# Decoder layer on one core: a new order of the work behind the cross attention, idle transposes on TensorE, and two jobs of piece 0 on GpSimd

**Profile.** How to read it: one execution, slowest core, us unless ns; L and a number is a source line. 1 busy time by engine, 2 the same in 40 slices (tenths; PEclk the granted TensorE clock), 3 DMA queues, 4 the chain that set the end, 5 groups by cost and what they waited for, 6 DMA issues and landing times.

```text
span 300.5 us, 7217 instructions
## 1 busy us (share of the span) xinstructions
PE 252.7 (84%) x2702; PEld 175.7 (58%) x2702; DVE 182.5 (61%) x475; ACT 123.4 (41%) x271; POOL 130.9 (44%) x194
## 2 busy tenths in 40 slices
PE   4799998958999898998787979999999999960940
PEld 4655477837788787776543655666666556530520
DVE  1599458656687889994557422544444777750790
ACT  2412259674655665875243222333333333300041
POOL 8900003571000217777567300555555555552690
PEclk9999999995899999999799998999999999995795
DMA  7999996600000002259512143354444443104941
GB/s 220 336 342 348 350 212 113 205 1 2 2 4 2 2 4 73 91 151 308 159 55 89 70 114 100 110 158 132 132 123 134 134 131 108 45 2 135 349 163 53
DMA packets 37410, 39.54 MB, mean 132 GB/s; under 512 B 5076, under 2 KB 35200, under 8 KB 37377
## 3 DMA queue, kind: packets, MB, share of 16 engines
q1 hardware_dynamic: 33536, 30.66, 35.9%
q0 software_dynamic: 3840, 8.43, 8.0%
HBM read 27.49 MB, written 13.68 MB: 137 GB/s over the span
## 4 chain that ended last, share of the span: by engine, by line
PE 59%; DVE 23%; issue 6%; DMA 4%; ACT 2%; SPq 2%; POOL 1%; DVEq 0%; POOLq 0%
PE psum L770 14%; PE psum L788 6%; PE psum L700 4%; PE psum L523 4%; DVE negmax L993 4%; PE psum L752 4%; DVE region_w L997 3%; PE psum L668 3%; PE psum L571 2%; PE psum L597 2%; PE psum L686 2%; PE psum L720 2%; DMA region_q<-in_ctx_dram 2%; PE psum L650 2%; PE psum L780 2%
## 5 line engine op out<-in xcount | busy, mean ns | idle before, releaser
L1406 POOL DMA_INDIRECT routed_rows<-region_w,dest x48 | 47.9, 998 | 56.0 <-DVE region_w L1095 48.6
L770 PE MATMUL psum<-big,region_o 128*64 x192 | 48.2, 396 | 0.4 <-ACT region_o L1271 0.4
L1376 POOL DMA_INDIRECT sorted_rows<-region_v,row_i x32 | 31.7, 989 | 10.1 <-issue 7.2
L770 PEld LDWEIGHTS psum<-big,region_o 128*64 128x64 f32 x192 | 25.0, 140 | 15.6 <-issue 5.6
L1271 ACT ACTIVATE region_o<-psum,nw 128x256 f32<-128x256 f32 x48 | 20.0, 470 | 33.4 <-PE psum L752 33.4
L1083 DVE TENSOR_TENSOR region_w<-psum,region_w 128x256 f32<-128x256 f32 x24 | 10.2, 424 | 38.7 <-ACT region_w L1276 38.7
L772 PE MATMUL psum<-big,region_o 128*64 128x256 f32 x128 | 32.7, 401 | 0.0
L1140 ACT ACTIVATE region_w<-psum 128x512 f32<-128x512 f32 x35 | 19.4, 599 | 17.7 <-PE psum L686 14.8
L788 PE MATMUL psum<-big,region_o 128*64 x96 | 24.9, 382 | 1.3 <-DVE region_o L1086 1.2
L993 DVE TENSOR_REDUCE negmax<-psum 128x16 f32<-128x1024 f32 x16 | 19.5, 1216 | 10.4 <-PE psum L668 10.4
L1172 ACT ACTIVATE res<-res,shift,scales 128x256 f32<-128x256 f32 x24 | 13.7, 593 | 24.6 <-DVE shift L921 24.5
(11 more groups left out here) (206 smaller groups left out, 592.4 us busy)
## 6 DMA issues: line engine op xcount, KB each, us to landing
big<-in_L_ffn_w_dram SPq DMA_DIRECT2D x3, 2560.0 KB, 20.1
region_q<-sorted_rows SPq DMA_DIRECT2D x64, 64.5 KB
big<-routed_rows SPq DMA_DIRECT2D x8, 512.0 KB, 7.7
big<-in_L_ffn_w_dram SPq DMA_DIRECT2D x3, 768.0 KB, 8.1
sorted_rows<-fill SPq DMA_DIRECT2D x1, 2064.0 KB, 26.4
region_q<-sorted_rows SPq DMA_DIRECT2D x16, 129.0 KB
big<-in_L_ffn_w_dram SPq DMA_DIRECT2D x3, 512.0 KB, 5.4
res<-in_x_dram SPq DMA_DIRECT2D x2, 512.0 KB, 4.7
```

Source lines behind the costliest of these rows:

```text
L770: mm(gu[0:HT, n * GU:(n + 1) * GU], xT_b[:, c, n * P:n * P + HT], big[:, c * GU:][:, bass.ds(at[n], GU)], start=(c == 0), stop=(c == KC - ...
L1376: g.indirect_dma_start(sorted_rows[:, :], bass.IndirectOffsetOnAxis(ap=row_i[:, t, k:k + 1], axis=0), send[:, t, k, :], None).then_inc(sor ...
L1406: g.indirect_dma_start(routed_rows[:, :], bass.IndirectOffsetOnAxis(ap=dest[:, slot, n:n + 1], axis=0), y_e[slot][:, n, :], None, bounds_c ...
```

**Old kernel.**

- time before, median of 3 runs: 302.54 us (301.14 to 305.76)
- profiled execution, own time: 302.26 us
- profiled execution, span: 300.5 us
- mean granted TensorE clock: 0.941
- busy: PE / DVE / ACT / POOL: 252.7 / 182.5 / 123.4 / 130.9 us

**Task.**

```python
def _L0_attn_ref(x, Wq, Wk, Wv, Wo):
    q, k, v = (einsum('bsd,ed->bse', x, W) for W in (Wq, Wk, Wv))
    kvt = cumsum(k * v, axis=-2) * sqrt(256) / seq
    return einsum('bse,fe->bsf', q * kvt, Wo)

def _L0_xattn_ref(x, ctx, pos_map, ctx_pos_map, Wq, Wkv, Wout, bout):
    q = apply_axial_rope((x @ Wq).reshape(b, n, 32, 8), pos_map)
    k, v = split(ctx @ Wkv, 2, axis=-1)
    k = apply_axial_rope(k.reshape(b, ctx_n, 32, 8), ctx_pos_map)
    w = softmax(einsum('bqhd,bkhd->bhqk', q, k) * scale, axis=-1)
    return einsum('bhqk,bkhd->bqhd', w, v).reshape(b, n, 256) @ Wout + bout

def _L0_ffn_ref(x, norm_w, router_w, w1, w2, sg, su, sd):   # H 256, I 128, E 32, K 4
    flat = _rmsnorm(x, norm_w).reshape(-1, H)
    topk_w, topk_ids = top_k(softmax(flat @ router_w.T), K)
    topk_w = topk_w / sum(topk_w)
    xs = flat rows, sorted by expert
    g, u = split(ragged_dot(xs, w1, group_sizes), 2)
    ys = ragged_dot(silu(g) * u, w2, group_sizes)
    routed = sum over a token's 4 rows of ys * topk_w
    shared = silu(flat @ sg) * (flat @ su) @ sd
    return x + routed + shared

x = _layernorm(x + _L0_attn_ref(x, ...))
x = _layernorm(x + _L0_xattn_ref(x, ctx_1024, ...))
x = _layernorm(x + _L0_ffn_ref(x, ...))
```

**Patch.** The two drain steps of the attention are written out in a new order on TensorE, VectorE and ScalarE, with piece 5 and 6 projected next to each other, the last pieces' work in another order between the shared products, and g of product 2 ahead of the tile counts. The PSUM banks of these groups are dealt anew. VectorE's product for u of 0 goes from the middle of the table to behind it. GpSimd normalises the two tiles of piece 0 and sums their one-hot rows, which VectorE did; VectorE makes the two variance terms of pieces 4, 5 and 6, which GpSimd did. GpSimd's last sends of piece 3 are mixed with the factors of pieces 5 and 6. SyncE reads two rows' addresses instead of six before it waits for the sorted rows. TensorE gets transposes of the identity whose result nobody reads: 3 ahead of each of three query transposes, 13 in the first attention step, 22 ahead of the experts, 40 ahead of the last stage.

```diff
--- before.py
+++ after.py
@@ -307,9 +310,8 @@
         def due(name, s):
             return [i for i, at in enumerate(AT[name]) if at == s]
         idle_sum = lambda s: 6 + (s - 4) // 2 % 2
-        for s in range(STEPS):
-            if s < B:
-                group(("S", s), "V", 0, RT)
+        for s in range(B):
+            group(("S", s), "V", 0, RT)
             if s > PV_LAG and s % 2 == 1:
                 group(("O", (s - PV_LAG) // 2), "A", 6 + (s - PV_LAG) // 2 % 2)
             for tile in due("spread", s):
@@ -318,40 +320,53 @@
                 group(("rank", i), "A", 5)
             for i in due("turned", s):
                 group(("hT", i), "A", idle_sum(s))
-            if 0 <= s - T_LAG < B:
+            if s >= T_LAG:
                 for u in range(KC * (s - T_LAG), KC * (s - T_LAG) + KC):
                     group(("T", u), "A", 4 + u % 2)
             for i in due("y", s):
                 group(("y", i), "V", idle_sum(s))
-            for i in due("scored", s):
-                group(("r", i), "A", idle_sum(s))
-
-        group(("inv", 7), "V", 7)
-        group(("y", 6), None, 7)
-        group(("g", 0), "A", 0)
-        group(("hT", 5), "A", 6)
+            if s < B - 1:
+                for i in due("scored", s):
+                    group(("r", i), "A", idle_sum(s))
+
+        group(("r", 3), "A", 1)
+        for u in range(KC * (B - 1), KC * B):
+            group(("T", u), "A", 4 + u % 2)
+        group(("inv", 6), "V", 6)
+        group(("O", 7), "A", 0)
+        group(("rank", 3), "A", 5)
+        group(("hT", 4), "A", 3)
+        group(("inv", 7), "V", 2)
+        group(("r", 4), "A", 4)
+        group(("y", 5), "V", 7)
+        group(("y", 6), "V", 6)
+        group(("g", 0), None, 0)
         group(("rank", 4), "A", 5)
+        group(("u", 0), None, 1)
+        group(("hT", 5), "A", 3)
+        group(("g", 1), None, 2)
         group(("r", 5), "A", 4)
-        group(("u", 0), None, 1)
-        group(("hT", 6), "A", 6)
+        group(("hT", 6), "A", 3)
+        group(("u", 1), None, 7)
+        group(("r", 6), "A", 4)
         group(("rank", 5), "A", 5)
-        group(("r", 6), "A", 4)
-        group(("g", 1), "A", 2)
+        group(("g", 2), None, 6)
         group(("rank", 6), "A", 5)
-        group(("u", 1), None, 3)
         group(("total", 0), None, 4)
-        group(("g", 2), "A", 0)
         group(("u", 2), None, 1)
-        group(("g", 3), "A", 2)
+        group(("g", 3), None, 0)
+        group(("u", 3), None, 3)
         group(("tables", 0), None, 5)
-        group(("u", 3), None, 3)
-        group(("sd", 0), None, 6)
+        group(("sd", 0), None, 2)
         group(("sd", 1), None, 7)
-        group(("sd", 2), None, 4)
-        group(("sd", 3), None, 0)
-        DRAINS["V"] += [("y", 6), ("total", 0), ("u", 0), ("u", 1), ("tables", 0), ("u", 2), ("u", 3)]
+        group(("sd", 2), None, 6)
+        group(("sd", 3), None, 4)
+        DRAINS["V"] = [key for key in DRAINS["V"] if key not in (("inv", 6), ("inv", 7), ("y", 5), ("y", 6))]
+        DRAINS["V"] += [("inv", 6), ("inv", 7), ("y", 5), ("y", 6), ("total", 0), ("u", 0), ("u", 1), ("tables", 0), ("u", 2), ("u", 3)]
         DRAINS["V"] += [("sd", i) for i in range(PR)]
-        DRAINS["A"] = [key for key in DRAINS["A"] if key[0] != "g"] + [("g", n) for n in range(4)]
+        last_read = [("r", 3), ("T", KC * (B - 1)), ("T", KC * B - 1), ("O", 7), ("rank", 3), ("hT", 4), ("r", 4), ("rank", 4), ("hT", 5),
+                     ("r", 5), ("hT", 6), ("r", 6), ("rank", 5), ("rank", 6)]
+        DRAINS["A"] = [key for key in DRAINS["A"] if key not in last_read] + last_read + [("g", n) for n in range(4)]
         FULL = {key: i + 1 for i, key in enumerate(GROUPS)}
         READ = {key: (act_drained if r == "A" else dve_drained, i + 1)
                 for r in DRAINS for i, key in enumerate(DRAINS[r])}
...
@@ -444,10 +459,10 @@
                     for n in range(2):
                         load(rows_in[slot][HT:P, n, :], sorted_rows[bass.ds(at[2 + n], HT), :], row_in[slot])
             sp.wait_ge(*READ[("tables", 0)])
-            first = [rows_at(b) for b in range(IN_SLOTS)]
+            first = {b: rows_at(b) for b in range(2)}
             sp.wait_ge(sorted_written, 16 * TT * TOP)
             for b in range(IN_SLOTS):
-                load_rows(b, first[b])
+                load_rows(b, first[b] if b < 2 else rows_at(b))
             for b in range(IN_SLOTS, BLOCKS):
                 at = rows_at(b)
                 sp.wait_ge(e_yw, 2 * (b - IN_SLOTS + 1))
...
@@ -571,9 +586,14 @@
                             ins = mm(ps(("qx", i - 1))[:, t * D:(t + 1) * D], xT[:, c, tok:tok + P], xaq_s[:, c, :],
                                      start=(c == 0), stop=(c == KC - 1))
                     complete(ins, ("qx", i - 1))
+            def keep_busy(where, n):
+                for k in range(n):
+                    tr(where[:, 0:P], ident[:, :], ident[:, :])
             for i in range(PR):
+                acquire(pe, ("qT", i))
+                if i > 0:
+                    keep_busy(ps(("qT", i)), 3)
                 pe.wait_ge(qrot_ready, i + 1)
-                acquire(pe, ("qT", i))
                 for c in range(KC):
                     for t in range(2):
                         at = c * D + t * P
...
+            for s in range(B):
+                scores_of(s)
+                if s == 0:
+                    acquire(pe, ("T", 0))
+                    keep_busy(ps(("T", 0)), 13)
                 if s >= PV_LAG:
                     values(s - PV_LAG)
                 for tile in due("spread", s):
@@ -677,19 +710,24 @@
                     ranked(i)
                 for i in due("turned", s):
                     turned(i)
-                if 0 <= s - T_LAG < B:
-                    for g in range(KC):
-                        u = KC * (s - T_LAG) + g
-                        acquire(pe, ("T", u))
-                        pe.wait_ge(probs_ready, s - T_LAG + 1)
-                        for k in range(4):
-                            ins = tr(ps(("T", u))[:, k * P:(k + 1) * P],
-                                     probs[(s - T_LAG) % 2][:, (KC * k + g) * P:(KC * k + g + 1) * P], ident[:, :])
-                        complete(ins, ("T", u))
+                if s >= T_LAG:
+                    turned_probs(s - T_LAG)
                 for i in due("y", s):
                     projected(i)
-                for i in due("scored", s):
-                    scored(i)
+                if s < B - 1:
+                    for i in due("scored", s):
+                        scored(i)
+            values(B - 2)
+            scored(3)
+            turned_probs(B - 1)
+            spread_inverse(6)
+            values(B - 1)
+            ranked(3)
+            turned(4)
+            spread_inverse(7)
+            scored(4)
+            projected(5)
+            projected(6)
...
@@ -720,23 +758,21 @@
                         ins = mm(ps(("sd", i))[:, t * D:(t + 1) * D], shared_T[:, c, tok:tok + P], sd_s[:, c, :],
                                  start=(c == 0), stop=(c == KC - 1))
                 complete(ins, ("sd", i))
-            spread_inverse(7)
-            projected(6)
             shared_up(0, ("g",))
+            ranked(4)
+            shared_up(0, ("u",))
             turned(5)
-            ranked(4)
+            shared_up(1, ("g",))
             scored(5)
-            shared_up(0, ("u",))
             turned(6)
+            shared_up(1, ("u",))
+            scored(6)
             ranked(5)
-            scored(6)
-            shared_up(1, ("g",))
+            shared_up(2, ("g",))
             ranked(6)
-            shared_up(1, ("u",))
             tile_counts()
-            shared_up(2), shared_up(3, ("g",))
+            shared_up(2, ("u",)), shared_up(3)
             tables()
-            shared_up(3, ("u",))
             for i in range(PR):
                 shared_down(i)
 
@@ -795,6 +831,7 @@
             pe.wait_ge(ld_late, 3 * 16 * (KC + 1))
             for key in (("tables", 0), ("u", 3), ("sd", 3)):
                 pe.wait_ge(*READ[key])
+            keep_busy(bank[7], 22)
             w = {0: find_weights(0)}
             transposed_in(0), transposed_in(1)
             gate_up(0, w[0])
@@ -808,6 +845,7 @@
                     gate_up(b + 1, w[b + 1])
                 down(b, w[b])
 
+            keep_busy(bank[2], 40)
             for t in range(TT):
                 pe.wait_ge(ld_y[t], 16)
                 if t >= 2:
...
@@ -941,11 +979,17 @@
                 if i == 0:
                     dve.wait_ge(bias_added, PR)
                 add_stats(("y", i), PIECES[i], mv_ready)
+                if i >= VE_BY_DVE:
+                    sl = tiles_of_piece(i)
+                    dve.wait_ge(mv_ready, TT + end_of_piece(i))
+                    v.tensor_scalar(ve[:, 0, sl], mv[:, sl, 1], LN_EPS, None, ALU.add)
```

(176 more changed lines are left out.)

1 line of the change is left out of this document (removed).

**Forecast.** Behind the attention TensorE in program order was taken to set the end, in the attention VectorE the nearer limit, the last stage arriving rows. Gains of 2.7 + 2 + 1 + 0.5 + 0.5 = 6.7 us gave 295.8 us, between 290 and 301.

**Outcome.** New time over old: 1.009, so slower.

The change is not faster but a little slower: 303.29 us median of 19 runs (299.91 to 307.69) against 302.43 us of the kernel before (19 runs, 297.53 to 305.76); the ratio is 1.009, with a 95% interval of 1.0054 to 1.0126. Timed once more on another occasion it took 304.06 us (10 runs) against 302.58 (31 runs), ratio 1.0046 (0.9989 to 1.0102). The 31 executions of the kernel before fall into 14 of up to 301.2 us and 17 of 302.5 us and more, of which no trace shows the shorter kind, and the ratios leave out what lies over 1.5% above a kernel's fastest, so they are not the quotients of the medians. I forecast 295.8.

What follows compares the result with a forecast made beforehand.

Steps and rivals of the forecast that it cites:

- The step that failed: Behind the attention: u of product 2 waits for VectorE's bank and both last pairs precede the tables, giving back about 1.4 us.
- three other places: Low clock priced at the last projection (four matmuls 2.05 us), first steps (eight transposes 1.90 against 0.88), experts (0.41 us each).
- The drain of the attention: Two drain steps: reordering fills TensorE's idle time, last projection about 3 us earlier at full clock.
- The first steps: First attention steps: idle transposes keep the clock, saving 2 us in all on transposes, scores and values.
- Piece 0 on GpSimd: In the attention: taking piece 0's normalising (0.56 us) and its sum from VectorE brings 1 us.
- The tile counts 4 us earlier: Behind the last projection: tile counts about 4 us earlier, although g of product 2 now stands ahead of them.
- GpSimd's last send of rows: Behind the attention: last sends move up by about as much as the 2.5 to 3 us net, rows no later than TensorE.
- The idle transposes ahead of the experts: Experts' start: 22 transposes cost 2.4 us, partly under the wait for rows, and give back half-speed matmuls; about 0.5 us gained.
- ahead of the last stage: Last stage, said to be paced by arriving rows: another 0.5 us gained.
- The way named for the other side: Idle transposes do not hold the clock and run at its low level; little saved in the attention; 304 us.
- Its two prices: Under the 304 us case: 22 transposes at 0.24 us put 5 us in front of the experts; late tables add 1.4.

**Why the prediction was wrong.**

**The main cause: the new order makes TensorE stand still for 5.9 us behind the tile counts, and then work at the low clock.** The prediction had seen that u of product 2 waits for the bank which VectorE frees behind its table, and that both last pairs stand ahead of the tables, and priced it at 1.4 us. From the end of the counts to the end of the shared down product the traces show 16.9 us before and 21.4 after (21.7 in another execution of the change): 4.5 us. With TensorE kept at work by 44 more idle transposes in that gap the stretch was 18.8 us. So 2.6 us are the clock, and the other 1.9 are left to the new order. The clock was granted at 0.57 of full speed between 165 and 170 us: the first two of three products, which take 1.9 us each at the high level, took 3.8 and 2.6. With the gap filled the kernel took 299.91 us, 0.9944 of the kernel before; with the old order put back in this one stretch it took 299.17, 0.9957 of it; the change itself took 304.06, 1.0046, on the same occasion. The step that failed is this price, 1.4 us where 4.5 were measured: idle time was priced as idle time, without what the clock does behind it, although the prediction priced exactly that at three other places. The Trainium skill states the rule ("TensorE: Matmul & The Clock Gate", section "What's actually happening"): the throttled state is the default, and activity releases it. The trace agrees, with 0.57 behind the gap and 1.00 where it was filled. But this is not the whole distance to the forecast of 295.8 us: with the gap filled the trace is 3.3 us shorter than that of the kernel before, not 6.7. The rest is in the terms that follow.

**The drain of the attention: forecast 3 us earlier at the last projection. Right, but a stop that wasn't foreseen can eat it.** From the last scores to the end of the last projection it was 18.1 us before. Two executions of the change itself were traced: in the first it was 13.9, and in five variants of the change it was 13.3 to 15.2; that is 3 to 5 us, as much as forecast or more. In the second, from which the numbers of the change here are taken where nothing else is said, it was 17.9: in the middle of a rank group (the matmuls that rank a tile's tokens within their experts) TensorE stood still 2.29 us with nothing to wait for, the clock fell to 0.50, and two projections took 3.6 us where they take 2.0 at the high level. In the other four traces with as many instructions ahead of this point the stop took 1.08 to 1.20 us, and in one of them the clock fell behind it. Without any idle transposes the stop was absent; with 22 small ones at the very start of the program, as many instructions as the change has ahead of this point, it was back with 1.35 us. So the idle transposes of the first steps buy 2.1 us there and move a late point of the instruction stream to where it hurts. The Trainium skill ("Runtime: NRT & Kernel Launch", section "Instruction fetch mechanics") says that instructions are refilled in blocks of 16 KiB by a DMA queue of the engine, and that this is mostly hidden. The traces list such transfers, one of them 2 to 3 us before TensorE goes on in each of the six traces that have the stop; that the stop is one of them that was not hidden is my inference, as the trace does not name the engine.

**The first steps: forecast 2 us. Right.** First to seventh scores took 22.7 us before, 20.4 with the idle transposes, and 22.5 and 22.0 in the two runs without them there.

**Piece 0 on GpSimd: forecast 1 us; it brought 0.1.** From the seventh to the sixteenth scores it is 42.4 us before and 42.3 after. The term counted what VectorE is freed of and left out that the same work is slower on GpSimd and stays on the chain: 1.23 us for a tile of 128 by 256, against 0.28 on the chain and 0.40 by itself on VectorE. No run put this job back alone, so that this ate the term is read from the chain and not tested. The Trainium skill ("GPSIMD Engine Reference", section "Performance versus the Vector engine") has an add of two inputs at 1.96 times VectorE's duration; here, with one input and two scalars for each partition, it is 3.1 times.

**The tile counts 4 us earlier, one more than the last projection: wrong.** The stage from the last projection to the end of the counts took 12.7 us instead of 11.5. It is not g of product 2, which now stands ahead of them: with that product put back behind the counts the stage took 12.7 us still, and TensorE waited 2.21 us there, instead of 0.40, for VectorE's sum of the last tile's one-hot rows. So VectorE's work for the last tiles sets this end, and the prediction had looked at TensorE's order alone. From the sixteenth scores the counts end 2.9 us earlier than before in one trace of the change and 1.1 later in the one with the long stop. GpSimd's last send of rows, forecast to move up by about as much as TensorE's work, was issued 4.7 us earlier than before, counted from the start of the attention's steps, in that one trace and 0.7 us earlier in the other; the experts waited for no rows in either.

**The idle transposes ahead of the experts, forecast 0.5 us, and ahead of the last stage, forecast 0.5: neither brought anything.** The experts' start took 6.8 us before and 6.8 with the 22. Without them it took 6.7 and 6.6 in two runs and 5.2 in a third, in which the clock happened to hold. The last stage took 23.0 us before, after, and in the runs without its 40.

**The way named for the other side** (the idle transposes do not hold the clock, 304 us) came out near in time and wrong in cause: where they stand they held it; it was lost where none stand. Its two prices, 5 and 1.4 us, add up to 309 and not to 304, so that its 304 lie near the 303.29 measured is luck.

The stages of the change's second trace against the one of the kernel before are, in order: -2.3 us in the first steps, -0.1 in the other steps, -0.2 to the last projection, +1.2 to the counts, +4.5 to the end of the down product, 0 at the experts' start, -0.3 in the experts, 0 in the last stage, and 0.3 from the start, which gives 3.1 us of the 3.2 between the two spans, 300.5 and 303.7. In its first trace, whose stop was short, the stages from the attention's start on give 0.65 us less than before, and a start that was 4.75 us later makes the loss. The medians, over runs that vary by 3 to 5 us in either direction, differ by 0.9 and 1.5 us, and the ratios of 1.009 and 1.0046 put the loss at 2.7 and 1.4 us. How much of the timed loss is the stretch behind the counts, how much the stop and how much the start stays open; that mending the stretch alone is worth about 3 us of time is shown by two runs, each in its own way.

**What to carry to other kernels.**

A wait of TensorE has two prices, its length and what the clock does to the work behind it; when an order is changed, look for the longest new gap and price the matmuls behind it at the low level (here 5.9 us of gap, and 2.6 us more behind it). Idle transposes paid only in gaps behind which the clock had fallen: they brought 2.1 to 2.3 us in the first steps, about 3 us of timed gain in the gap that had none, and nothing in two other places. They are instructions too, and shift the whole program behind them. And before a product is called the reason for a late result, look at which wait ends last there: with the product moved away the stage took as long, as VectorE was the one that ended last.

**What the runs showed of the hardware that was not expected.**

- TensorE stopped for 1.1 to 2.3 us in the middle of a group of matmuls, without a semaphore, in the same group of the program in every version with as many instructions ahead of it (six traces), also when those were put 135 us away; with 22 transposes fewer there was no stop.
- After the same waits of 1.65 and 0.57 us at the experts' start the granted clock fell in two runs and held in a third; the stage took 6.7, 6.6 and 5.2 us. The instructions and waits of this stage are the same in the three, so they alone do not decide it. After 5.7 to 6.0 us without work it fell each time (four versions).
- The first 20 us scatter between executions by themselves: the sixteen matmuls of 256 columns at 14 us took 3.69 us in the kernel before (granted clock 1.00 from 15 to 20 us) and 5.33 in the change without idle transposes (0.72), whose program is the same up to there, and its attention steps began at 67.2 us instead of 64.8. In the first profile of the change they took 5.51 us, with the granted clock recorded as 1.00, and the steps began at 69.5.
